# Staged query and key rows of a linear attention: another layout in DRAM, wider loads, and a second queue

**Profiler page.** The page is one execution under the profiler, slowest core; times in us unless marked ns, Lnnn a source line. Parts: engine busy times, 40 slices in busy tenths (PEclk is TensorE's granted clock), DMA queues, the critical chain, the costliest instruction groups (busy, mean ns, idle before and its releaser), DMA issues.

```text
span 2147.9 us, 30448 instructions
## 1 busy us (share of the span) xinstructions
PE 1852.1 (86%) x9786; PEld 1364.6 (64%) x9786; DVE 1284.1 (60%) x3056; ACT 632.8 (29%) x1126; POOL 554.3 (26%) x831
## 2 busy tenths in 40 slices
PE   4799878997099999953798698799999999999998
PEld 3555465546088889942345344488778878877886
DVE  7777367745533333357355356776676666667677
ACT  2446543564222222235265264300110010001000
POOL 5212351224636553033132033310001001110000
PEclk8989997997599999986798799899999999999999
DMA  9100000001324231132900911010000000000001
GB/s 361 55 3 2 2 1 2 4 2 67 130 79 129 88 117 50 31 99 71 150 4 13 165 20 45 10 35 24 20 20 20 29 11 30 20 29 11 30 10 40
DMA packets 62357, 108.85 MB, mean 51 GB/s; under 512 B 7444, under 2 KB 41750, under 8 KB 61208
## 3 DMA queue, kind: packets, MB, share of 16 engines
q1 hardware_dynamic: 55992, 82.32, 14.6%
q0 software_dynamic: 6240, 24.91, 3.6%
HBM read 69.33 MB, written 37.88 MB: 50 GB/s over the span
## 4 chain that ended last, share of the span: by engine, by line
PE 74%; DVE 13%; DMA 3%; ACT 3%; issue 3%; POOL 2%; SPq 0%; POOLq 0%; DVEq 0%; ACTq 0%
PE PS L1852 49%; PE PS L2022 7%; PE PS L2032 6%; PE PS L1894 4%; DMA qk_mem<-STGR 2%; POOL slot_mem L971 1%; ACT PR L1154 1%; DVE AC L1785 1%; PE PS L2129 1%; DVE MP L1454 1%; PE PS L1945 1%; PE PS L1863 1%; PE PS L1898 1%; PE PS L2042 1%; PE PS L1878 1%
## 5 line engine op out<-in xcount | busy, mean ns | idle before, releaser
L1785 DVE SCALAR_TENSOR_TENSOR AC<-PS,WP,AC 128x256 f32<-128x256 f32 x896 | 392.2, 479 | 201.7 <-PE PS L1852 196.1
L1852 PE MATMUL PS<-EH,XH 128*128 128x512 f32 x1024 | 410.2, 401 | 0.3
L1852 PE MATMUL PS<-EH,XL 128*128 128x512 f32 x1024 | 404.7, 395 | 0.0
L1852 PE MATMUL PS<-EL,XH 128*128 128x512 f32 x1024 | 404.6, 395 | 0.0
L1154 ACT ACTIVATE PR<-PS 128x1024 f32<-128x1024 f32 (+4 forms) x448 | 270.9, 653 | 249.0 <-PE PS L2022 192.4
L935 POOL TENSOR_SCALAR_AFFINE_SELECT PR<-PR 128x128 f32<-128x128 f32 x512 | 147.0, 292 | 462.0 <-ACT PR L1154 405.1
L1020 POOL TENSOR_TENSOR EL<-ER,EH 128x1024 fp32r<-128x1024 f32 x32 | 77.2, 2414 | 639.4 <-ACT EH L1250 639.4
L1454 DVE TENSOR_REDUCE MP<-PS 128x1 f32<-128x512 f32 (+3 forms) x384 | 196.8, 553 | 62.4 <-PE PS L1894 44.7
L1852 PEld LDWEIGHTS PS<-EH,XL 128*128 128x128 f32 x1024 | 193.1, 189 | 45.5
L1852 PEld LDWEIGHTS PS<-EH,XH 128*128 128x128 f32 x1024 | 193.0, 189 | 45.6 <-DVE AC L1785 2.0
L1852 PEld LDWEIGHTS PS<-EL,XH 128*128 128x128 f32 x1024 | 193.2, 189 | 42.1
(11 more groups left out here) (313 smaller groups left out, 2842.8 us busy)
## 6 DMA issues: line engine op xcount, KB each, us to landing
slot_mem<-OT SPq DMA_DIRECT2D x68, 256.0 KB, 3.1
ER<-in_ew SPq DMA_DIRECT2D x64, 256.0 KB, 2.8
R<-in_w POOLq DMA_DIRECT2D x12, 896.0 KB, 5.0
qk_mem<-STGR SPq DMA_DIRECT2D x8, 1024.0 KB, 15.5
Q<-qk_mem SPq DMA_DIRECT2D x24, 256.0 KB, 10.4
RW<-in_w POOLq DMA_DIRECT2D x6, 896.0 KB, 5.8
XT<-slot_mem SPq DMA_DIRECT2D x39, 128.0 KB, 2.0
slot_mem<-YO SPq DMA_DIRECT2D x39, 128.0 KB, 1.7
```

What stands on the lines that cost most here:

```text
L1785: dve.scalar_tensor_tensor(out=acc, in0=PS[:, 2 + t % 4, e * D:(e + 1) * D], scalar=weights[:, t, e:e + 1], in1=acc, op0=ALU.mult, op1=ALU ...
L1852: ins = pe.matmul(out_, a, w, start=first and n == 0, stop=last and n == len(pairs) - 1, skip_group_check=True)
```

**Timings so far.**

- median of three runs: 2148.68 us (2147.22 to 2150.21)
- profiled execution: 2149.52 us, span 2147.9 us
- TensorE busy: 1852.1 us, 86%
- VectorE, ScalarE, GpSimd busy: 1284.1, 632.8, 554.3 us
- stores `qk_mem<-STGR`: 8 of 1024 KB, 15.5 us to landing (median)
- loads `Q<-qk_mem`: 24 of 256 KB, 10.4 us to landing (median)
- share of the chain in `qk_mem<-STGR`: 2%

**Task.**

```python
q = (hidden_states @ Wq.T).reshape(b, t, H, D)
k = (hidden_states @ Wk.T).reshape(b, t, H, D)
v = (hidden_states @ Wv.T).reshape(b, t, H, D)
q = _feature_map(q, gamma, beta)      # layer norm over the head's 16
k = _feature_map(k, gamma, beta)
q = q * D ** (-0.5)
attn = jnp.einsum('bqhd,bkhd->bhqk', q, k) ** 2
attn = jnp.where(mask, attn, 0.0)
o = jnp.einsum('bhqk,bkhd->bqhd', attn, v)
z = jnp.sum(attn, axis=-1)
o = o / (jnp.swapaxes(z, 1, 2)[..., None] + EPS)
```

**Modification.** The rows in DRAM are ordered by head, high or low part, and element, in rows of 1024 values (4 KB). A store becomes two, one for the high and one for the low parts. A stack of three times 16 partitions is loaded with two transfers, of 32 and of 16 partitions, where there were three of 16. SyncE issues the loads of `h` 0, GpSimd those of `h` 1, ahead of its masks; each has a semaphore of its own, and TensorE waits for both.

```diff
-        qk_mem = nc.dram_tensor("qk_mem", [B, 2, 2, P, 2, S], F32, kind="Internal").ap()
+        qk_mem = nc.dram_tensor("qk_mem", [B, 2, 2, HN // 2, 2, HD, S], F32, kind="Internal").ap()
...
+        def stacked_rows(eng, L, b, c, what, h):
+
+            stg_out[what].wait(eng, (L, b, c))
+            src = qk_mem[b, c, "qk".index(what)].rearrange("(p h) n d s -> h n d p s", h=2)[h]
+            dst = (Q if what == "q" else K[h])[STK * h:STK * h + 3 * HD, 4 * c:4 * c + 4, :].bitcast(F32)
+            both, again = (slice(0, 2 * HD), slice(2 * HD, 3 * HD)) if what == "q" else (slice(HD, 3 * HD), slice(0, HD))
+            eng.dma_start(dst[both], src.rearrange("n d p s -> (n d) p s")).then_inc(qk_rows[h][c].sem, 16)
+            eng.dma_start(dst[again], src[0]).then_inc(qk_rows[h][c].sem, 16)
...
             def staged_out(L, b, c, what):
-                stg_lo.wait(sp, (L, b, c, what, 1))
-                sp.dma_start(qk_mem[b, c, "qk".index(what)],
-                             STGR[:, "qk".index(what), :, :].bitcast(F32)).then_inc(stg_out[what].sem, 16)
-
-            def stacked_rows(L, b, c, what):
-
-                stg_out[what].wait(sp, (L, b, c))
-                src = qk_mem[b, c, "qk".index(what)].rearrange("(p h d) n s -> h n d p s", p=4, h=2)
                 for h in range(2):
-                    dst = (Q if what == "q" else K[h])[STK * h:STK * h + 3 * HD, 4 * c:4 * c + 4, :].bitcast(F32)
-                    for r, n in ((0, 0), (1, 0), (2, 1)) if what == "q" else ((0, 0), (1, 1), (2, 0)):
-                        sp.dma_start(dst[HD * r:HD * r + HD], src[h, n]).then_inc(qk_rows[c].sem, 16)
+                    stg_lo.wait(sp, (L, b, c, what, h))
+                for n in range(2):
+                    sp.dma_start(qk_mem[b, c, "qk".index(what), :, n, :, :], STG[what][n].bitcast(F32)
+                                 ).then_inc(stg_out[what].sem, 16)
...
-                    stacked_rows(1, b, c, "q")
-                    stacked_rows(1, b, c, "k")
+                    stacked_rows(sp, 1, b, c, "q", 0)
+                    stacked_rows(sp, 1, b, c, "k", 0)
...
             for b in range(B):
+                if b:
+                    st_done.wait(pool, (1, b - 1, "st", NQ - 1, TB - 1, 3))
+                else:
+                    pool.wait_ge(q_zero, 2)
+                for c in range(2):
+                    stacked_rows(pool, 1, b, c, "q", 1)
+                    stacked_rows(pool, 1, b, c, "k", 1)
                 mask(1, b)
...
-                        qk_rows[st[1] // 2].wait(pe, (L, b))
+                        for h in range(2):
+                            qk_rows[h][st[1] // 2].wait(pe, (L, b))
```

More of the change, by code:

```diff
@@ L299, in adaln_kernel @@
         sums_tr = tally("sums_tr")
-        qk_rows = [tally(f"qk_rows{n}") for n in range(2)]
+        qk_rows = [[tally(f"qk_rows{h}_{n}") for n in range(2)] for h in range(2)]
         x_hat = tally("x_hat")
@@ L440, in adaln_kernel @@
                 for c in range(2):
-                    qk_rows[c].plan((L, b), 16 * 12)
+                    for h in range(2):
+                        qk_rows[h][c].plan((L, b), 16 * 4)
                     for what in "qk":
-                        stg_out[what].plan((L, b, c), 16)
+                        stg_out[what].plan((L, b, c), 16 * 2)
                 continue
```

**Predicted.** The prediction took the late last store of staged rows, queued behind loads, to bound layer 1's attention start. Gains of 11.7 and 12.5 us, 24 us together, less 1 to 2 us, gave 2126 us, range 2121 to 2136.

**After the run.** The edit cost 0.53% of the run time.

The changed kernel takes 2158.38 us (median of six runs, 2156.0 to 2164.01); beside it the kernel before took 2148.19 us. The ratio is 1.0053 with an interval of 1.004 to 1.0066: 10.2 us slower, where 22 us faster was forecast.

A forecast was written before the change was run, and what follows sets the result against it.

The forecast's parts named there:

- What bounds the kernel: Layer 1's attention waits for the last store of staged rows, behind some 3 MB of loads in one queue, 26 us.
- What the stores cost: At layer 1's start: bytes unchanged, the store itself not the cost, 4 to 5 us for 2 MB.
- The 256 GB/s that it cited for the first stretch: Average DMA rate before the change while stores ran alone with the first loads; all-load stretch behind them: 121 GB/s.
- Which stores lie on the path: Before layer 1's attention, the chain of waits ends in the last store, landing 26.07 and 26.96 us after issue.
- The gain at that last store: ScalarE's first squares start earlier by 11.7 us in one batch and 12.5 us in the other, wholly on the path.
- The loads: Wider loads in two queues: last store lands near 1038 us, or 1031 us; V projections then set attention's start.
- the allowance of 1 to 2 us: Taken off the 24 us gain for added issuing on GpSimd and stores sharing the engines.
- The way to slower: GpSimd's queue delays loads, first scores wait over 12 us longer: 2155 us or more; chance of slower 0.04.
- A 0.92 for faster: Chance given that the whole changed kernel is faster; same 0.04, slower 0.04.

**Why the prediction was wrong.**

**What bounds the kernel: right.** The forecast said that layer 1's attention starts when the last store of staged rows lands, and that the store is late because of the loads ahead of it in its queue. All kernels with that path shortened got faster: with stores in one run of 128 rows and half of the loads on GpSimd's queue the kernel took 2139.1 us, and with loads of 32 partitions as well (which read other rows, so that this run gives a time and not the attention) 2126.7 us, against 2147 to 2148 us for the kernel before.

**What the stores cost: wrong, and this is the step that failed.** The forecast said that the change leaves the bytes as they are, and counted 4 to 5 us for 2 MB of stores. The 256 GB/s that it cited for the first stretch would have given 8 us; its term fits the old form of the store, which moved 414 GB/s from 1012 to 1014 us with nothing else in flight. The bytes are the same, but the form isn't. With the rows of a head's high and low parts next to each other, the DRAM side of one store becomes 8 blocks of 16 rows with gaps between them. The first 1 MB of stores landed 3.9 us after its issue in the kernel before, and in the changed kernel 9.7 us after (1015.99 to 1025.73 us). In the kernel before with that store alone the DMA was busy to a share of 0.51 at 202 GB/s while it had only stores to do (1015 to 1019 us), and the time was 2162.66 us; with the same 4 KB rows in one run of 128 it was 0.97 at 383 GB/s and 2147.93 us. That is the main cause: the store's new form costs 14.7 us in the kernel before, 22.9 us with 16-partition loads on two queues, and about 32 us in the changed kernel (2158.38 against 2126.7 us, with other rows loaded), more than all that the change brings.

The traces' records of single packets (pieces of one row that a DMA engine moves) show why the share is half. While the changed kernel had only stores in flight (1018 to 1025 us), exactly 8 packets of 4 KB were in progress for 82% of the time and never more than 11; in the kernel before with its store split into two runs of 128 rows (1012 to 1014.5 us) it was exactly 16 for 74% of the time. By the Trainium skill, page "DMA: Bandwidth & Descriptors", section "Why a DMA increments its semaphore by 16 and not by 1", a transfer uses the largest number of DMA engines up to 16 that divides the slowest dimension (above 1) of both its sides. By that rule a store with 8 heads outermost gets 8 of 16 engines; the traces agree, with 8 packets in progress and shares of 0.50 and 0.51 where stores in one run had 16 and 0.97.

**Which stores lie on the path: incomplete.** The forecast followed the last store alone. The stores of the first half of the heads had little slack before: the first of them was issued at 1011.27 us and landed 3.9 us later, and ScalarE wrote that part of the buffer again from 1015.72 us. In their new form they lost it: they land 10 to 11 us after their issue, and ScalarE waited 10.15 us for the staging buffer, and so the last store is issued 5.3 us later in one batch and 5.4 us in the other. The gain at that last store, 11.7 and 12.5 us in the forecast, was used up by its form too: from its issue to its landing it came to 0.6 us in one batch and nothing in the other (25.49 and 27.02 us), where with stores in one run and loads of the same shape and queue the last store took 15.49 and 16.51 us.

**The loads: right in kind, too early in time.** The forecast was that wider loads in two queues bring the last store in by 1031 to 1038 us, so that the V projections set the start, and 2126 us. With the stores in one run of 128 rows and loads of that shape and queue, the kernel took 2126.7 us; that the two numbers meet so closely is in part luck. The last store landed at 1040.96 us and V was done at 1038.48 us, so the store still set the start. In the other batch it landed 4.6 us after V (1201.34 and 1196.7 us), and before that ScalarE had waited 3.99 us for a store of the first half of the heads. From the start of the layer's attention in each batch to ScalarE's first squares, its trace is 10.4 and 6.6 us shorter than that of the kernel before, where the forecast had 11.7 and 12.5 us; the allowance of 1 to 2 us does not cover that. The second queue brought 8.8 us (2147.93 to 2139.1 us), and the width about 11 to 12 us (2139.1 to 2126.7 us, where the kernel before took 2148.34 and 2146.94 us beside them). By the Trainium skill, page "SBUF — State Buffer", section "Door 1: The DMA port swizzle", a transfer's rate depends on how many of the buffer's ports its partitions reach, and 32 partitions reach twice as many as 16; the gain from the width agrees in its direction.

**The way to slower: another one came.** The forecast named loads that come late from GpSimd's queue. The first scores waited 3.8 and 5.0 us for such a load in the changed kernel, less than the 8.29 and 8.88 us before, and the second queue is a gain once the stores are undisturbed. A 0.92 for faster was too sure, since the store's new form had not been priced.

**What to carry to other kernels.**

When a layout is changed to make the loads wider, look at what it does to the other side: write down the outermost dimension of each side of each transfer. Here 8 on the store's DRAM side held the DMA at a share of 0.51, and 128 gave 0.97. A layout that serves the reader with one wide transfer can make the writer's rows fall into 8 blocks, and then the writer pays: 9.7 us in place of 3.9 us for the first 1 MB. And before a transfer is called off the path, ask how much slack it has: here stores that had at most half a us to spare got onto the path when their time more than doubled.

**What the runs showed of the hardware that was not expected.**

- A mean DMA share near 0.5 with only one kind of transfer in flight was a sign of its form here, not of a lack of work: 0.51 for 8 x 16 rows and 0.97 for 128 rows of the same 4 KB.
- The stores of 8 x 16 rows did not go at one pace. In the kernel before with that store alone, 89 GB/s moved while only the first two were in flight (1011 to 1014 us) and 202 GB/s later (1015 to 1019 us), at shares of 0.48 and 0.51; the median packet of 4 KB took 0.33 us at first and 0.16 us later. Why is open.
- Row length did not matter at this size: two stores of 4 KB rows in place of one with 8 KB gave a ratio of 0.9991 (0.998 to 1.0002).
- Width paid only where the stores went on at full rate: about 11 to 12 us there, and no more than 3.6 us beside the slow stores (2161.96 against 2158.38 us).
- Half of the loads on a second queue, to the other half of the partitions, was worth 8.8 us with stores in one run, and nothing measurable beside the slow stores (2162.66 and 2161.96 us). The loads themselves went no faster: 124 GB/s with 16-partition loads of both queues in flight (1020 to 1024 us), as against 121 GB/s with one queue in the kernel before. That fewer loads stand ahead of the last store in its queue is the likely reason; it was not tested alone.
